# Mixture of experts in blocks: each block's rows scattered to token order as they are made, with wide loads at the end

## The chip, the cores and the metric

The kernel runs on one core of one Trainium2 chip. The metric is the time of one execution on the device, in microseconds. It is given as the median of three runs, with the lowest and the highest. All data are float32 outside the attention's split operands.

## The reference

One transformer layer: attention with a residual, then a mixture of experts with a residual. The attention is untouched by the change and is not spelled out here. Every token goes to its two best experts of eight, each weighted by its softmax score, and to a shared expert.

```python
# shapes: x (4, 1024, 128) float32, 4096 tokens; E = 8 experts, K = 2, D = 128, F = 512, FS = 256
x = x + attention(layernorm(x))           # 16 heads of 8, rotary, page-causal mask of 32 tokens
xt = layernorm(x).reshape(-1, D)
scores = softmax(xt @ gate_w.T)
topk_w, topk_i = top_k(scores, K)
combine = (one_hot(topk_i, E) * topk_w[..., None]).sum(axis=1)
a = silu(einsum('nd,edf->enf', xt, gate_k)) * einsum('nd,edf->enf', xt, up_k)
y = einsum('end,ne->nd', einsum('enf,efd->end', a, down_k), combine)
shared = silu(xt @ sh_gate) * (xt @ sh_up) @ sh_down
out = x + (y + shared)
```

## The kernel before

The tokens lie in x_all as 32 tiles (NT) of 128 tokens by 128 values, in 8 chunks (NCH) of four tiles (TC). The stages follow one another: projections, attention (16 groups of four heads), output projection and the second layer norm, routing, the shared expert together with the scatter of tokens, the expert blocks, and the combination.

Routing and scatter. DVE makes the normalised chunks xn2 (L874, double buffered), POOL keeps a copy of each in xn2_all (L568), and PE and DVE find the two best experts of each token and its two weights (top_w, L918). DVE then works out, for each token and each of its two choices, a place in a list of 71 blocks (NBLK) of 128 rows that is sorted by expert (place_u, L948). Every expert begins a new block, so some rows of some blocks belong to no token. POOL then issues 64 indirect writes (L577), one for each tile and choice: 128 rows of 512 bytes go to their places in x_scr in HBM. x_scr was cleared during the attention by six DMAs of SP (L463) from zero_sb. While POOL scatters, the other engines compute the shared expert.

Blocks. SP waits until all 64 writes have landed (L492). For each block m it loads 128 rows of x_scr into xb (L486, two buffers), once block m - 2 has been turned (s_bx), and stores the block's result from yb to y_scr (L490, two buffers) once ACT has copied it (s_by). Slot m of PE is: gate and up products of block m (L1223, L1224, 512 columns each), turn of block m + 1 (L1216), the four down products of block m - 2 (L1237), and the four turns of the activation of block m - 1 (L1229). ACT does silu(m) (L698), the copy of the turned block m + 1 (L692), and the copy-out of block m - 2 from PSUM to yb (L703). DVE does the product (L969) and the copy of the turned activation (L973). All engines run the slots in counted loops of two slots each, and a register holds the expert's number.

Combination. When all blocks are stored, POOL issues 64 indirect reads (L585), one for each tile and choice, of 128 rows each from y_scr into y_got. For each tile that has arrived DVE multiplies it by the token's weight and adds it to x_all (L996, 64 instructions), and SP stores each chunk of four tiles (L514).

All DMAs of SP go through one queue (hardware_dynamic on the page) and those of POOL through another (software_dynamic); both are served by the core's 16 DMA engines. The order on each engine is written out by hand. A wait stops whatever is behind it on that engine.

Of the kernel before, what the change touches and what calls it, by code (L numbers as in the profile page):

```python
# [7 lines left out]
F32 = mybir.dt.float32  # L8
# [27 lines left out]
EPS = 1e-5  # L36
SCALE = 1.0 / float(np.sqrt(D))
# [103 lines left out]
def build(nc, x, wq, w_down, wk_up, wv_up, wo, gate_w, gate_k, up_k, down_k, sh_gate, sh_up, sh_down,  # L141
# [5 lines left out]
    x_scr = nc.dram_tensor("x_scr", (PLACES, E), F32).ap()  # L147
    y_scr = nc.dram_tensor("y_scr", (PLACES, E), F32).ap()
    m_scr = nc.dram_tensor("m_scr", (NG, 2, 3, HG * W), BF16).ap()

    with ExitStack() as ctx:
# [16 lines left out]
        zero_sb = sb("zero_sb", [P, E])  # L168
# [60 lines left out]
        xn2_all = view(NT * E, (NT, E))  # L229
# [46 lines left out]
        b_exp = sb("b_exp", [1, NBLK], I32)  # L276

# [73 lines left out]
        s_bl = [sem(f"block_loaded{i}") for i in range(2)]  # L351
# [10 lines left out]
        s_bo = [sem(f"block_stored{i}") for i in range(2)]  # L362
        s_yg = [sem(f"outputs_gathered{n}") for n in range(NCH)]
# [15 lines left out]
        def _(sp):  # L379
# [139 lines left out]
        def _(pool):  # L519
# [7 lines left out]
            pool.memset(zero_sb[:], 0.0).then_inc(s_z, 1)  # L527
# [63 lines left out]
        def _(act):  # L591
# [98 lines left out]
            def block_t(m, par):  # L690
                act.wait_ge(s_bx, m + 1)
                act.activation(xb_t[:, par], ps[0][:, 0:P], ACT.Copy).then_inc(s_bt, 1)  # L692

            def block_silu(m, par):
                act.wait_ge(s_bg, m + 1)
                if not (isinstance(m, int) and m < 2):
                    act.wait_ge(s_ba, m - 1)
                act.activation(b_silu[:, par], ps[1 + par][:], ACT.Silu).then_inc(s_bs, 1)  # L698
# [6 lines left out]
            def slot(m, par, lap):  # L705
                block_silu(m, par)
                if not (isinstance(m, int) and m + 1 >= NBLK):
                    block_t(m + 1, 1 - par)
                if not (isinstance(m, int) and m < 2):
                    block_y(m - 2, par, lap - 1)  # L710

            act.sem_inc(s_by, 1)
            block_t(0, 0)
            for m in range(2):
                slot(m, m, 0)
            with act.Fori(1, NBLK // 2) as p:
                for par in range(2):
                    slot(p * 2 + par, par, p)
            slot(NBLK - 1, 0, NBLK // 2)
            block_y(NBLK - 2, 1, (NBLK - 2) // 2)  # L720
            block_y(NBLK - 1, 0, (NBLK - 1) // 2)


        @block.vector
        def _(dve):
# [192 lines left out]
            chain(dve.tensor_tensor(top_w[:], top_va[:, :, 0:2], over(e_sum[:].unsqueeze(2), 2), ALU.mult))  # L918
# [47 lines left out]
            def block_act(m, par):  # L966
                dve.wait_ge(s_bs, m + 1)
                dve.wait_ge(s_bu, m + 1)
                dve.tensor_tensor(b_act[:, par], b_silu[:, par], ps[3 + par][:], ALU.mult).then_inc(s_ba, 1)  # L969

            def block_act_t(m, par):
                dve.wait_ge(s_bp, m + 1)
                dve.tensor_copy(b_act_t[:, par], ps[5 + par][:]).then_inc(s_bc, 1)  # L973

            def slot(m, par):
                block_act(m, par)
                if not (isinstance(m, int) and m < 1):
                    block_act_t(m - 1, 1 - par)

            for m in range(2):  # L980
                slot(m, m)
            with dve.Fori(1, NBLK // 2) as p:
                for par in range(2):
                    slot(p * 2 + par, par)
            slot(NBLK - 1, 0)
            block_act_t(NBLK - 1, 0)
# [321 lines left out]
```

## Time and profile before

| | us |
|---|---|
| median of 3 runs | 1010.26 (1009.93 to 1013.68) |
| profiled execution, whole time | 1011.12 |
| its span (first to last instruction) | 1009.2 |
| granted TensorE clock over the span | 0.886 |
| attention, roughly | 125 to 530 |
| tokens' indirect writes beside the shared expert | 598 to 682 |
| expert blocks | 683 to 916 |
| indirect reads, weighted adds and output stores | 916 to 1009 |

How to read it: the span is what the profile's times refer to, and the whole time is 1.9 us more. Busy is the time in which an engine executes an instruction. A row of the chain gives a start, a length and the instruction or transfer that the next one waited for. Durations of one instruction are those of the profiled execution. The granted clock is in parts of 2.4 GHz.

### The profile page before, as it was taken

What the parts mean: (1) busy time and instruction counts of PE and PEld (TensorE: products, weight loads), DVE (VectorE), ACT (ScalarE), POOL (GpSimd) and SP (SyncE); (2) the same over time, 40 slices, a digit from 0 to 9 for tenths busy, and PEclk for the clock granted to TensorE, in tenths of its full rate; (3) what the DMA queues carried; (4) which work ended last, traced back from release to release, by engine and by line L of the source; (5) the groups of instructions that cost most, each with busy time, mean ns of one, the idle gap of its engine ahead of it and who ended that gap; (6) DMA issues with size and microseconds to landing.
All of it is one profiled execution on the core that took longest, in us unless ns stands there. A gap on an engine that the chain in (4) does not pass through costs nothing.

```text
span 1009.2 us, 16255 instructions
## 1 busy us (share of the span) xinstructions
PE 734.4 (73%) x4993; PEld 358.8 (36%) x4994; DVE 610.4 (60%) x1063; ACT 467.5 (46%) x952; POOL 224.6 (22%) x303
## 2 busy tenths in 40 slices
PE   1872598888888888888885759508999999992000
PEld 0430122222222222222224735304666666661000
DVE  4794889999999999999806663202444444441122
ACT  1342177777777777777772314202333333330000
POOL 1574111111111111111100127770000000004775
PEclk9996599999999999999998569858999999996555
DMA  6124102222222212222110001111111111111322
GB/s 173 38 92 154 63 2 67 66 67 67 66 67 67 66 51 63 67 66 67 35 33 0 1 11 52 52 52 32 41 42 40 41 42 42 42 39 36 82 71 70
DMA packets 61278, 56.15 MB, mean 56 GB/s; under 512 B 9069, under 2 KB 52261, under 8 KB 61228
## 3 DMA queue, kind: packets, MB, share of 16 engines
q1 hardware_dynamic: 57132, 47.10, 15.9%
q0 software_dynamic: 4096, 8.40, 2.9%
q8 instruction: 29, 0.48, 0.2%
q14 instruction: 21, 0.17, 0.1%
HBM read 33.19 MB, written 22.34 MB: 55 GB/s over the span
## 4 chain that ended last, share of the span: by engine, by line
PE 44%; DVE 25%; POOL 14%; issue 9%; ACT 4%; DMA 3%; POOLq 0%; DVEq 0%; SPq 0%; ACTq 0%
DVE mx L822 19%; PE ps L1094 8%; PE ps L1223 6%; PE ps L1237 6%; PE ps L1224 6%; POOL arena L585 6%; POOL x_scr L577 6%; PE ps L1080 5%; ACT arena L639 3%; PE ps L1048 3%; PE ps L1229 3%; PE ps L1065 2%; POOL w_arena L541 2%; DMA k_scr<-arena 1%; POOL arena L533 1%
## 5 line engine op out<-in xcount | busy, mean ns | idle before, releaser
L822 DVE TENSOR_REDUCE mx<-ps 128x2 f32<-128x1024 f32 (+3 forms) x352 | 341.2, 1024 | 25.9 <-PE ps L1048 25.7
L639 ACT ACTIVATE arena<-ps 128x512 f32<-128x512 f32 x576 | 300.2, 605 | 78.3 <-PE ps L1080 76.7
L1048 PE MATMUL ps<-arena 48*128 48x512 bf16 (+4 forms) x768 | 165.0, 344 | 42.4 <-DVE mx L822 28.1
L1080 PE MATMUL ps<-arena 51*128 51x512 bf16 (+4 forms) x768 | 177.8, 331 | 21.0 <-ACT arena L639 18.9
L1094 PE MATMUL ps<-arena,v_all 128*9 128x512 f32 (+3 forms) x1536 | 155.6, 492 | 10.1 <-ACT arena L639 10.0
L585 POOL DMA_INDIRECT arena<-y_scr,place_u x64 | 64.8, 1012 | 257.5 <-DMA y_scr<-arena 238.3
L969 DVE TENSOR_TENSOR arena<-arena,ps 128x512 f32<-128x512 f32 x71 | 48.8, 687 | 121.2 <-PE ps L1224 121.2
L1080 PEld LDWEIGHTS ps<-arena 63*128 63x128 bf16 (+1 forms) x768 | 51.5, 95 | 133.9 <-ACT arena L639 110.6
L552 POOL CAST m_part<-m_neg 16x128 bf16<-16x128 f32 x32 | 8.9, 280 | 352.9 <-DVE m_neg L832 352.9
L973 DVE COPY arena<-ps 128x512 f32<-128x512 f32 x71 | 49.1, 691 | 48.7 <-PE ps L1229 48.7
L1048 PEld LDWEIGHTS ps<-arena 63*128 63x128 bf16 (+1 forms) x768 | 49.1, 95 | 82.0 <-DVE mx L822 59.0
L698 ACT ACTIVATE arena<-ps 128x512 f32<-128x512 f32 x71 | 42.4, 597 | 75.5 <-PE ps L1223 75.5
L1237 PEld LDWEIGHTS ps<-w_arena,arena 128*128 128x128 f32 x568 | 69.1, 192 | 22.3 <-issue 22.3
L1237 PE MATMUL ps<-w_arena,arena 128*128 x568 | 75.2, 275 | 1.8 <-DVE arena L973 1.8
L1223 PE MATMUL ps<-w_arena,arena 128*128 x142 | 75.6, 614 | 1.1 <-ACT arena L692 1.0
L1224 PE MATMUL ps<-w_arena,arena 128*128 x142 | 73.4, 599 | 0.0
L577 POOL DMA_INDIRECT x_scr<-arena,place_u x64 | 62.5, 977 | 41.3 <-issue 41.3
L996 DVE SCALAR_TENSOR_TENSOR x_all<-arena,top_w,x_all 128x128 f32<-128x128 f32 x64 | 17.5, 345 | 74.4 <-DMA arena<-y_scr,place_u 74.4
L1094 PEld LDWEIGHTS ps<-arena,v_all 128*9 128x9 f32 x1536 | 26.1, 89 | 66.0 <-issue 44.9
L692 ACT ACTIVATE arena<-ps 128x128 f32<-128x128 f32 x71 | 19.7, 277 | 64.2 <-PE ps L1216 64.2
L1216 PE MATMUL ps<-ident,arena 128*128 128x128 f32 x71 | 19.7, 277 | 37.5 <-DMA arena<-x_scr 37.5
L703 ACT ACTIVATE arena<-ps 128x128 f32<-128x128 f32 x71 | 19.7, 277 | 50.7 <-PE ps L1237 50.7
(141 smaller groups left out, 757.3 us busy)
## 6 DMA issues: line engine op xcount, KB each, us to landing
arena<-x_scr SPq DMA_DIRECT2D x71, 64.0 KB, 1.8
y_scr<-arena SPq DMA_DIRECT2D x71, 64.0 KB, 1.5
x_scr<-zero_sb SPq DMA_DIRECT2D x5, 768.0 KB, 8.0
q_scr<-arena SPq DMA_DIRECT2D x8, 384.0 KB, 3.4
k_scr<-arena SPq DMA_DIRECT2D x8, 384.0 KB, 3.9
arena<-q_scr SPq DMA_DIRECT2D x32, 96.0 KB
arena<-k_scr SPq DMA_DIRECT2D x32, 96.0 KB
arena<-q_scr SPq DMA_DIRECT2D x32, 64.0 KB
```

Of the source, the lines that this page charges most:

```text
L577: pool.indirect_dma_start(x_scr, bass.IndirectOffsetOnAxis(ap=place_u[i][:, t:t + 1], axis=0), xn2_all[:, t], None, bounds_check=PLACES - ...
L585: pool.indirect_dma_start(y_got[:, i, t], None, y_scr, bass.IndirectOffsetOnAxis(ap=place_u[i][:, t:t + 1], axis=0), bounds_check=PLACES - ...
L639: act.activation(prob[:, rr % 3, j:j + len(prs), 0:w], ps[4 + n % 3][:, 0:len(prs) * w].rearrange("p (j t) -> p j t", t=w), ACT.Exp, scale ...
L822: ins = dve.tensor_reduce(dst[:, :, r:r + n_r, qt % TC], two[:, :, at:at + n_r * w].rearrange("p h (a w) -> p h a w", w=w), AX.X, ALU.max)
L969: dve.tensor_tensor(b_act[:, par], b_silu[:, par], ps[3 + par][:], ALU.mult).then_inc(s_ba, 1)
L973: dve.tensor_copy(b_act_t[:, par], ps[5 + par][:]).then_inc(s_bc, 1)
L1048: ins = pe.matmul(banks[:, 2 * (n % 2) + h, at:at + w], q_op[i % 3][HALF_ROWS * h:HALF_ROWS * h + rows, r, qt * P:qt * P + P], k_op[i % 3] ...
L1080: ins = pe.matmul(ps[4 + n % 3][:, a * w + at:a * w + at + sw], k_op[i % 3][HALF_ROWS * h:HALF_ROWS * h + rows, pr, kt * P:kt * P + P], q_ ...
L1094: ins = pe.matmul(o_ps[32 * j:32 * j + D + 1, W - w:W], v_all[:, i, kt, j * (D + 1):(j + 1) * (D + 1)], prob[:, rr % 3, j, at:at + w], sta ...
L1223: pe.matmul(ps[1 + par][:], xb_t[:, par], wg_sb[:, e], start=True, stop=True).then_inc(s_bg, 1)
L1224: pe.matmul(ps[3 + par][:], xb_t[:, par], wu_sb[:, e], start=True, stop=True).then_inc(s_bu, 1)
L1237: ins = pe.matmul(ps[7][:, 0:E], b_act_t[:, par, c * P:c * P + P], wd_sb[:, e, c], start=(c == 0), stop=(c == F // P - 1))
```

## The change

- A row of x_scr has 130 values in place of 128 (ROW = E + 2): the token's 128 values, the row number in the output list as a float (choice times 4096 plus token), and the weight. POOL copies each xn2 chunk twice, into the halves of `rows` for the two choices, and fills the row numbers once; DVE writes the weights there. The clears write 1.0e6 into the row number, so rows that belong to no token point outside of the list.
- y_scr has 8192 rows in token order, one for each choice and token. After each block POOL converts the block's row numbers to integers (idx_u) and scatters the block's 128 result rows into y_scr with one indirect write that skips rows outside. SP's stores of y_scr are gone.
- ACT multiplies by the row's weight in its copy-out (scale taken from xb).
- xb has four buffers in place of two. SP loads block m after the copy-out of block m - 4 (s_by) and after its indices have been taken (s_bi).
- At the end SP waits for the last two scatters and loads y_got with 16 plain DMAs of four tiles each; DVE adds them with 16 additions of 512 columns, and SP stores each chunk after them.
- The counted loops of the blocks are written out on every engine, with constant addresses; the buffers of the inner activations move from the arena to the space of v_all. The order of work in PE's, ACT's and DVE's slots is as it was.

The diff without its context lines, and without renamed semaphores and slots that are only written out:

```diff
@@ -34,6 +34,8 @@
+ROW = E + 2
+NOWHERE = 1.0e6
@@ -144,8 +146,8 @@
-    x_scr = nc.dram_tensor("x_scr", (PLACES, E), F32).ap()
-    y_scr = nc.dram_tensor("y_scr", (PLACES, E), F32).ap()
+    x_scr = nc.dram_tensor("x_scr", (PLACES, ROW), F32).ap()
+    y_scr = nc.dram_tensor("y_scr", (TOP * B * T, E), F32).ap()
@@ -226,17 +228,18 @@
-        xn2_all = view(NT * E, (NT, E))
+        rows = view(TOP * NT * ROW, (TOP * NT, ROW))
-        xb = view(2 * E, (2, E))
+        xb = view(4 * ROW, (4, ROW))
-        b_silu = view(2 * F, (2, F))
-        b_act = view(2 * F, (2, F))
-        b_act_t = view(2 * F, (2, F))
-        yb = view(2 * E, (2, E))
+        spare = v_all[:].rearrange("p a b c -> p (a b c)")
+        b_silu = view(2 * F, (2, F), start=0, of=spare)
+        b_act = view(2 * F, (2, F), of=spare)
+        b_act_t = view(2 * F, (2, F), of=spare)
+        yb = view(2 * E, (2, E), of=spare)
@@ -458,10 +465,10 @@
-                    sp.wait_ge(s_z, 3)
+                    sp.wait_ge(s_z, 5)
-                             zero_sb[:].unsqueeze(1).to_broadcast([P, m1 - m0, E])).then_inc(s_xz, 16)
+                             zero_sb[:].unsqueeze(1).to_broadcast([P, m1 - m0, ROW])).then_inc(s_xz, 16)
@@ -482,35 +489,22 @@
-            def block_in(m, par):
-                sp.dma_start(xb[:, par], x_scr[bass.ds(m * P, P), :]).then_inc(s_bl[par], 16)
-            def block_out(m, par):
-                sp.wait_ge(s_by, m + 2)
-                sp.dma_start(y_scr[bass.ds(m * P, P), :], yb[:, par]).then_inc(s_bo[par], 16)
+            for m in range(NBLK):
+                if m >= 4:
+                    sp.wait_ge(s_by, m - 3)
+                    sp.wait_ge(s_bi, m - 3)
+                sp.dma_start(xb[:, m % 4], x_scr[m * P:m * P + P, :]).then_inc(s_bl[m % 4], 16)
+            y_v = y_scr.rearrange("(i n p) e -> i p n e", i=TOP, p=P)
-                sp.sem_inc(s_bo[par], 1)
-                block_in(par, par)
-            def slot(m, par):
-                sp.wait_ge(s_bx, m + 1)
-                block_in(m + 2, par)
-                if not (isinstance(m, int) and m < 2):
-                    block_out(m - 2, par)
-            slot(0, 0)
-            slot(1, 1)
-            slot(2, 0)
-            with sp.Fori(1, (NBLK - 3) // 2) as p:
-                for par in (1, 0):
-                    slot(p * 2 + (1 if par else 2), par)
-            for m in range(NBLK - 4, NBLK):
-                block_out(m, m % 2)
+                sp.wait_ge(s_bo[par], 16 * ((NBLK + 1 - par) // 2))
-                sp.wait_ge(s_c2, TC * (n + 1))
+                for i in range(TOP):
+                    sp.dma_start(y_got[:, i, n * TC:n * TC + TC], y_v[i, :, n * TC:n * TC + TC]).then_inc(s_yg[n], 16)
+            for n in range(NCH):
+                sp.wait_ge(s_c2, n + 1)
@@ -562,29 +558,42 @@
-            with pool.Fori(0, B) as b:
-                for half in range(2):
-                    own_wait(s_xn2, b * 2 + half + 1)
-                    pool.tensor_copy(xn2_all[:, bass.ds((b * 2 + half) * TC, TC)],
-                                     xn2[:, half].rearrange("p (t e) -> p t e", e=E)).then_inc(s_xk, 1)
+            for n in range(NCH):
+                pool.wait_ge(s_xn2, n + 1)
+                if n == 0:
+                    pool.iota(rows[:, :, E], pattern=[[P, TOP * NT]], base=0, channel_multiplier=1,
+                              allow_small_or_imprecise_dtypes=True).then_inc(s_ri, 1)
+                src = xn2[:, n % 2].rearrange("p (t e) -> p t e", e=E)
+                pool.tensor_copy(rows[:, n * TC:n * TC + TC, 0:E], src)
+                pool.tensor_copy(rows[:, NT + n * TC:NT + n * TC + TC, 0:E], src).then_inc(s_xk, 1)
+            pool.wait_ge(s_ri, 1)
+            pool.wait_ge(s_rw, 2)
-                                            xn2_all[:, t], None, bounds_check=PLACES - 1).then_inc(s_xs, 16)
-            for par in range(2):
-                pool.wait_ge(s_bo[par], 16 * ((NBLK + 1 - par) // 2) + 1)
-            for t in range(NT):
-                for i in range(TOP):
-                    pool.indirect_dma_start(y_got[:, i, t], None, y_scr,
-                                            bass.IndirectOffsetOnAxis(ap=place_u[i][:, t:t + 1], axis=0),
-                                            bounds_check=PLACES - 1).then_inc(s_yg[t // TC], 16)
+                                            rows[:, i * NT + t], None, bounds_check=PLACES - 1).then_inc(s_xs, 16)
+            def block_indices(m):
+                pool.wait_ge(s_bl[m % 4], 16 * (m // 4 + 1))
+                if m >= 4:
+                    pool.wait_ge(s_bo[m % 2], 16 * ((m - 4) // 2 + 1))
+                pool.tensor_copy(idx_u[:, m % 4:m % 4 + 1], xb[:, m % 4, E:E + 1]).then_inc(s_bi, 1)
+            block_indices(0)
+            for m in range(NBLK):
+                if m + 1 < NBLK:
+                    block_indices(m + 1)
+                pool.wait_ge(s_bi, m + 1)
+                pool.wait_ge(s_by, m + 1)
+                pool.indirect_dma_start(y_scr, bass.IndirectOffsetOnAxis(ap=idx_u[:, m % 4:m % 4 + 1], axis=0),
+                                        yb[:, m % 2], None, bounds_check=TOP * B * T - 1,
+                                        oob_is_err=False).then_inc(s_bo[m % 2], 16)
@@ -687,38 +696,28 @@
...
+            def block_y(m):
+                act.wait_ge(s_bd, m + 1)
+                if m >= 2:
+                    act.wait_ge(s_bo[m % 2], 16 * (m // 2))
+                act.activation(yb[:, m % 2], ps[7][:, 0:E], ACT.Copy, scale=xb[:, m % 4, E + 1:E + 2]).then_inc(s_by, 1)
...
-            def block_y(m, par, lap):
-                act.wait_ge(s_bd, m + 1)
-                act.wait_ge(s_bo[par], lap * 16 + 1)
-                act.activation(yb[:, par], ps[7][:, 0:E], ACT.Copy).then_inc(s_by, 1)
...
+                if m + 1 < NBLK:
+                    block_t(m + 1)
+                if m >= 2:
+                    block_y(m - 2)
@@ -915,7 +914,10 @@
-            chain(dve.tensor_tensor(top_w[:], top_va[:, :, 0:2], over(e_sum[:].unsqueeze(2), 2), ALU.mult))
+            dve.wait_ge(s_xk, NCH)
+            for i in range(TOP):
+                dve.tensor_tensor(rows[:, i * NT:i * NT + NT, E + 1], top_va[:, :, i], e_sum[:],
+                                  ALU.mult).then_inc(s_rw, 1)
@@ -963,38 +965,32 @@
...
+                dve.wait_ge(s_yg[n], 16 * TOP)
+                dve.tensor_tensor(x_all[:, n * TC:n * TC + TC], y_got[:, 0, n * TC:n * TC + TC],
+                                  x_all[:, n * TC:n * TC + TC], ALU.add).then_inc(s_c1, 1)
+            add_first(0)
-                dve.wait_ge(s_yg[n], 16 * TOP * TC)
-                for i, s_c in enumerate((s_c1, s_c2)):
-                    for t in range(n * TC, n * TC + TC):
-                        if i == 1:
-                            dve.wait_ge(s_c1, t + 1)
-                        dve.scalar_tensor_tensor(x_all[:, t], y_got[:, i, t], top_w[:, t, i:i + 1], x_all[:, t],
-                                                 ALU.mult, ALU.add).then_inc(s_c, 1)
+                if n + 1 < NCH:
+                    add_first(n + 1)
+                dve.wait_ge(s_c1, n + 1)
+                dve.tensor_tensor(x_all[:, n * TC:n * TC + TC], y_got[:, 1, n * TC:n * TC + TC],
+                                  x_all[:, n * TC:n * TC + TC], ALU.add).then_inc(s_c2, 1)
@@ -1207,58 +1203,48 @@
...
-            def block_turn(m, par, lap):
-                pe.wait_ge(s_bl[par], lap * 16 + 16)
...
+            def block_turn(m):
+                pe.wait_ge(s_bl[m % 4], 16 * (m // 4 + 1))
...
+                pe.transpose(ps[0][:, 0:P], xb[:, m % 4, 0:E], ident[:]).then_inc(s_bx, 1)
...
+            def block_down(m, e):
+                pe.wait_ge(s_bc, m + 1)
+                if m >= 1:
+                    pe.wait_ge(s_by, m)
...
-                pe.wait_ge(s_by, m + 1)
...
+                if m + 1 < NBLK:
+                    block_turn(m + 1)
+                if m >= 2:
+                    block_down(m - 2, expert(m - 2))
+                if m >= 1:
+                    block_act_turn(m - 1)
```

## Rows read from the trace of the kernel before

**Rows 1.** Part 1 of the page: busy time, share, instructions
```profile
PE 734.4 (73%) x4993; PEld 358.8 (36%) x4994; DVE 610.4 (60%) x1063; ACT 467.5 (46%) x952; POOL 224.6 (22%) x303
```

**Rows 2.** Table of stretches: length, engines' busy time, PEclk, DMA share, GB/s
```profile
260.00:480.00 220.00, 196.44 (x1757) 63.57 (x1753) 199.42 (x252) 172.21 (x331) 23.69 (x68) 1.00 0.23 65
600.00:680.00 80.00, 42.56 (x184) 26.79 (x184) 15.71 (x23) 17.34 (x21) 61.02 (x63) 0.78 0.15 52
684.00:914.00 230.00, 227.84 (x1199) 153.68 (x1198) 97.21 (x142) 81.45 (x212) 0.00 (x0) 0.99 0.14 39
916.00:1009.00 93.00, 0.00 (x0) 0.00 (x0) 17.53 (x64) 0.19 (x1) 64.80 (x64) 0.51 0.25 68
```

**Rows 3.** Queries by line: durations min/median/max in ns, first and last start
```profile
L577 POOL DMA_INDIRECT x_scr<-arena,place_u x64: 972/972/1217, 598.6 to 679.3; - x64
...
L585 POOL DMA_INDIRECT arena<-y_scr,place_u x64: 1006/1010/1118, 918.6 to 1001.6; - x64
...
L962 DVE TENSOR_TENSOR x_all<-ps,x_all x8: 692/692/693, 604.0 to 646.2; 128x512 f32 x8
...
L568 POOL COPY arena<-arena x8: 610/613/678, 556.1 to 575.9; 128x512 f32 x8
...
L380 SPq DMA_DIRECT2D x_all<-in_L_attn_x_dram x1: 900/900/900, 0.8 to 0.8; - x1
...
DMA to landing us min/median/max: 6.5/6.5/6.5
```

**Rows 4.** Chain of waits at the end: start us, us, what
```profile
914.72 1.17 PE ps L1237 x8
...
915.91 0.29 ACT arena L703
...
916.22 1.54 DMA y_scr<-arena
...
1001.60 2.64 DMA arena<-y_scr,place_u
```

**Rows 5.** One slot of the block stage in order of time: start, length, instruction
```profile
803.22 1.02 PE L1223 MATMUL ps<-w_arena,arena 128*128 x2
...
804.94 0.27 PE L1216 MATMUL ps<-ident,arena 128*128 128x128 f32 x1
...
805.05 1.06 PE L1237 MATMUL ps<-w_arena,arena 128*128 x8
...
805.94 0.60 PE L1229 MATMUL ps<-ident,arena 128*128 128x128 f32 x4
...
806.14 0.28 ACT L703 ACTIVATE arena<-ps 128x128 f32<-128x128 f32 x1 [0.62 <-PE ps L1237]
...
806.38 0.63 PE L1223 MATMUL ps<-w_arena,arena 128*128 x1
```

**Rows 6.** Chain of waits at the start of the block stage
```profile
679.34 2.24 DMA x_scr<-arena,place_u
...
681.67 1.74 DMA arena<-x_scr
683.42 0.14 issue
```

**Rows 7.** Table of stretches: loads of x_all, and a clear of x_scr
```profile
4.00:10.00 6.00, 0.00 (x0) 0.00 (x0) 0.00 (x0) 0.00 (x0) 0.97 (x3) 1.00 1.05 297
388.00:392.00 4.00, 3.90 (x32) 1.18 (x34) 3.65 (x5) 2.91 (x6) 0.00 (x0) 1.00 0.70 219
```

**Rows 8.** Part 5 of the page: costliest groups, ACT in the blocks
```profile
L698 ACT ACTIVATE arena<-ps 128x512 f32<-128x512 f32 x71 | 42.4, 597 | 75.5 <-PE ps L1223 75.5
...
L703 ACT ACTIVATE arena<-ps 128x128 f32<-128x128 f32 x71 | 19.7, 277 | 50.7 <-PE ps L1237 50.7
```

**Rows 9.** Part 6 of the page: DMA issues, KB, us to landing
```profile
arena<-x_scr SPq DMA_DIRECT2D x71, 64.0 KB, 1.8
```

More of the change, by code:

```diff
@@ L350, in build @@
         s_xs = sem("tokens_scattered")
-        s_bl = [sem(f"block_loaded{i}") for i in range(2)]
+        s_rw = sem("row_weights_ready")
+        s_ri = sem("row_indices_ready")
+        s_bl = [sem(f"block_loaded{i}") for i in range(4)]
+        s_bi = sem("block_indices_ready")
         s_bx = sem("block_turned")
@@ L361, in build @@
         s_by = sem("block_out_copied")
-        s_bo = [sem(f"block_stored{i}") for i in range(2)]
-        s_yg = [sem(f"outputs_gathered{n}") for n in range(NCH)]
+        s_bo = [sem(f"block_scattered{i}") for i in range(2)]
+        s_yg = [sem(f"outputs_loaded{n}") for n in range(NCH)]
         s_c1 = sem("first_expert_added")
@@ L687, in _, with block_t @@
                     act.activation(silu[:, s % 2], ps[s % 2][:], ACT.Silu).then_inc(s_si, 1)
-            def block_t(m, par):
+            def block_t(m):
                 act.wait_ge(s_bx, m + 1)
-                act.activation(xb_t[:, par], ps[0][:, 0:P], ACT.Copy).then_inc(s_bt, 1)
-            def block_silu(m, par):
+                act.activation(xb_t[:, m % 2], ps[0][:, 0:P], ACT.Copy).then_inc(s_bt, 1)
+            def block_y(m):
[3 more added lines that the diff above has]
+                act.activation(yb[:, m % 2], ps[7][:, 0:E], ACT.Copy, scale=xb[:, m % 4, E + 1:E + 2]).then_inc(s_by, 1)
+            block_t(0)
+            for m in range(NBLK):
                 act.wait_ge(s_bg, m + 1)
-                if not (isinstance(m, int) and m < 2):
+                if m >= 2:
                     act.wait_ge(s_ba, m - 1)
-                act.activation(b_silu[:, par], ps[1 + par][:], ACT.Silu).then_inc(s_bs, 1)
-            def block_y(m, par, lap):
-                act.wait_ge(s_bd, m + 1)
-                act.wait_ge(s_bo[par], lap * 16 + 1)
-                act.activation(yb[:, par], ps[7][:, 0:E], ACT.Copy).then_inc(s_by, 1)
[L705 to L721, printed above, removed]
+                act.activation(b_silu[:, m % 2], ps[1 + m % 2], ACT.Silu).then_inc(s_bs, 1)
+                if m + 1 < NBLK:
+                    block_t(m + 1)
+                if m >= 2:
+                    block_y(m - 2)
+            block_y(NBLK - 2)
+            block_y(NBLK - 1)
         @block.vector
@@ L963, in _, with block_act_t @@
                                   x_all[:, bass.ds(n * TC, TC)], ALU.add).then_inc(s_sa, 1)
-            def block_act(m, par):
+            def block_act_t(m):
+                dve.wait_ge(s_bp, m + 1)
+                dve.tensor_copy(b_act_t[:, m % 2], ps[5 + m % 2]).then_inc(s_bc, 1)
+            for m in range(NBLK):
                 dve.wait_ge(s_bs, m + 1)
                 dve.wait_ge(s_bu, m + 1)
-                dve.tensor_tensor(b_act[:, par], b_silu[:, par], ps[3 + par][:], ALU.mult).then_inc(s_ba, 1)
@@ L971, in block_act_t @@
[L971 to L984, printed above, removed]
@@ L1209, in expert @@
             def expert(m):
-                return pe.value_load(b_exp[0:1, bass.ds(m, 1)], min_val=0, max_val=NE - 1)
-            def block_turn(m, par, lap):
-                pe.wait_ge(s_bl[par], lap * 16 + 16)
-                if not (isinstance(m, int) and m < 1):
+                return pe.value_load(b_exp[0:1, m:m + 1], min_val=0, max_val=NE - 1)
+            def block_turn(m):
+                pe.wait_ge(s_bl[m % 4], 16 * (m // 4 + 1))
+                if m >= 1:
                     pe.wait_ge(s_bt, m)
-                pe.transpose(ps[0][:, 0:P], xb[:, par], ident[:]).then_inc(s_bx, 1)
@@ L1218, in block_hidden, with block_act_turn @@
-            def block_hidden(m, par):
+                pe.transpose(ps[0][:, 0:P], xb[:, m % 4, 0:E], ident[:]).then_inc(s_bx, 1)
+            def block_act_turn(m):
+                pe.wait_ge(s_ba, m + 1)
+                for c in range(F // P):
+                    ins = pe.transpose(ps[5 + m % 2][:, c * P:c * P + P], b_act[:, m % 2, c * P:c * P + P], ident[:])
+                ins.then_inc(s_bp, 1)
+            def block_down(m, e):
+                pe.wait_ge(s_bc, m + 1)
+                if m >= 1:
+                    pe.wait_ge(s_by, m)
+                for c in range(F // P):
+                    ins = pe.matmul(ps[7][:, 0:E], b_act_t[:, m % 2, c * P:c * P + P], wd_sb[:, e, c],
+                                    start=(c == 0), stop=(c == F // P - 1))
+                ins.then_inc(s_bd, 1)
@@ L1219, in block_hidden @@
+            pe.wait_ge(s_sa, NCH + 1)
+            pe.wait_ge(s_be, 1)
+            block_turn(0)
+            for m in range(NBLK):
                 e = expert(m)
                 pe.wait_ge(s_bt, m + 1)
-                if not (isinstance(m, int) and m < 2):
+                if m >= 2:
                     pe.wait_ge(s_ba, m - 1)
-                pe.matmul(ps[1 + par][:], xb_t[:, par], wg_sb[:, e], start=True, stop=True).then_inc(s_bg, 1)
-                pe.matmul(ps[3 + par][:], xb_t[:, par], wu_sb[:, e], start=True, stop=True).then_inc(s_bu, 1)
@@ L1226, in block_act_turn @@
-            def block_act_turn(m, par):
-                pe.wait_ge(s_ba, m + 1)
-                for c in range(F // P):
-                    ins = pe.transpose(ps[5 + par][:, c * P:c * P + P], b_act[:, par, c * P:c * P + P], ident[:])
-                ins.then_inc(s_bp, 1)
-            def block_down(m, par):
-                e = expert(m)
-                pe.wait_ge(s_bc, m + 1)
-                pe.wait_ge(s_by, m + 1)
-                for c in range(F // P):
-                    ins = pe.matmul(ps[7][:, 0:E], b_act_t[:, par, c * P:c * P + P], wd_sb[:, e, c],
-                                    start=(c == 0), stop=(c == F // P - 1))
-                ins.then_inc(s_bd, 1)
@@ L1241, in slot @@
-            def slot(m, par, lap):
-                block_hidden(m, par)
-                if not (isinstance(m, int) and m + 1 >= NBLK):
-                    block_turn(m + 1, 1 - par, lap + par)
-                if not (isinstance(m, int) and m < 2):
-                    block_down(m - 2, par)
-                if not (isinstance(m, int) and m < 1):
-                    block_act_turn(m - 1, 1 - par)
-            pe.wait_ge(s_sa, NCH + 1)
-            pe.wait_ge(s_be, 1)
-            block_turn(0, 0, 0)
@@ L1253, in _ @@
-            for m in range(2):
-                slot(m, m, 0)
-            with pe.Fori(1, NBLK // 2) as p:
-                for par in range(2):
-                    slot(p * 2 + par, par, p)
-            slot(NBLK - 1, 0, NBLK // 2)
-            block_down(NBLK - 2, 1)
-            block_act_turn(NBLK - 1, 0)
-            block_down(NBLK - 1, 0)
+                pe.matmul(ps[1 + m % 2], xb_t[:, m % 2], wg_sb[:, e], start=True, stop=True).then_inc(s_bg, 1)
+                pe.matmul(ps[3 + m % 2], xb_t[:, m % 2], wu_sb[:, e], start=True, stop=True).then_inc(s_bu, 1)
```

22 lines of the change are left out of this document (16 added, 6 removed).

## The prediction

> **What bounds the kernel now.** I read the busy shares on the page first [rows 1]: PE, the busiest engine, is at 73%, so the kernel is a string of stages with different limits, and the second reading is a table of stages [rows 2]. Its columns are the length, the busy time of each engine, the granted TensorE clock, the DMA share and GB/s. From 260 to 480 us (attention) DVE and PE are both about 90% busy; the change leaves that code alone. From 600 to 680 us POOL is busy, from 684 to 914 PE is busy 227.84 of 230 us, and from 916 to 1009 PE does nothing and POOL is busy 64.80 us. The queries by line, third, name POOL's work [rows 3]: 64 indirect writes to x_scr, first and last start 598.6 and 679.3, so 1.28 us from one to the next (they stay), and 64 indirect reads of y_scr, from 918.6 to 1001.6, so 1.317 us from one to the next, of which 1.01 is the instruction.
>
> The fourth view is the chain of waits at the end [rows 4]. The last block's result is copied out by ACT from 915.91 to 916.20, stored from 916.22, and then POOL's gathers follow one another up to 1001.60; the last one lands at 1004.24 and the span ends at 1009.2. From the last y copy to the end are 93.0 us, set by the number of POOL's instructions and not by bytes (68 GB/s in that stretch).
>
> The fifth view is one slot of the block stage in order of time [rows 5], since the change puts a new wait there. PE's starts are: gate and up 803.22, turn of the next block 804.94, down 805.05, turn of the activation 805.94, next gate 806.38. These are 1.72 + 0.11 + 0.89 + 0.44 = 3.16 us without a gap. The stage's 230 us over 71 slots would be 3.24, with slower slots at both ends; I take 3.17 for the steady ones.
>
> **Part 1, the tail: what goes.** The 93.0 us after the last y copy go as they stand; nothing else runs under them.
>
> **Part 2, the tail: what takes its place.** (a) One indirect write, the last block's. From the landing that released POOL, 916.22 + 1.54 = 917.76 [rows 4], to its start at 918.6 [rows 3] are 0.84 us; from the start of an indirect write to its landing 2.24 [rows 6]. Together 3.1. (b) SP issues 16 plain loads of 256 KB, 4.19 MB in 512-byte pieces, 0.1 us after the landing (679.34 + 2.24 to 681.67 [rows 6]). The nearest rows are the loads of x_all at the start, 1.05 MB each with the same layout: the first landed 6.5 us after its issue [rows 3], and from 4 to 10 us both run with the engines full (share 1.05) at 297 GB/s [rows 7]. I take 290. The first one's bytes need 3.6 of its 6.5 us, which leaves 2.9 fixed. (c) The eight output stores, 2.1 MB, share the 16 engines. The loads are all issued early (16 short issues), so the stores queue behind them: 6.3 MB in all, 21.7 us, plus 2.9 = 24.6. (d) DVE: 16 adds of 128x512. The nearest is the add into x_all at L962, 0.69 us [rows 3]: 11 us in all against 14.5 us in which the loads arrive, so hidden. New tail 3.1 + 0.1 + 24.6 = 27.8 us; gain 65.2.
> Bounds: if the stores overlapped the loads wholly, 14.5 + 2.9, two adds of 0.7 and a store's landing of 1.5 [rows 4] give 20.3, so 4 us better. At 219 GB/s, the rate while a clear of x_scr runs [rows 7], 6.3 MB take 28.8 us, so 7 us worse.
> The trace gives 297 GB/s for queued loads of 1 MB. The Trainium skill (DMA: Bandwidth & Descriptors, Rules for kernel authors) asks for at least 1 MiB a DMA for the full rate, and these are of 256 KB; its section Measured gives 138 GB/s for 64 KB taken alone, and at that rate, as an estimate, the bytes would take 46 us instead of 22.
>
> **Part 3, the block stage: a new cycle.** Today SP loads block m+2 once block m has been turned, up to two slots ahead of its use, and PE shows no gap [rows 5]. In the changed kernel block m goes into the buffer of block m-4, whose weight column is read by ACT's copy-out of block m-4, so SP waits for that copy (s_by at m-3). ACT makes it in slot m-2, after PE's down of block m-4, and PE wants block m in slot m-1. Behind PE's turn of block m stands the down of block m-3, whose copy-out releases load m+1: a closed cycle, one lap a slot. Its steps:
> - turn of a block to the start of ACT's copy-out: 804.94 to 806.14, 1.20 us [rows 5]. That is for queued work: down alone takes 1.09 from its start (805.05) to ACT's [rows 5], and 1.19 where PE had waited (914.72 to 915.91 [rows 4]). So I take 1.30.
> - the copy: 0.28 (L703 [rows 8]). With a per-partition scale it has no row. Bounds are 0.28, the same shape, and 0.60, the 128x512 one (L698 [rows 8]); I take 0.28, the row of its size.
> - to the issue of the next DMA: 0.02 (916.20 to 916.22 [rows 4], a constant address, as all are now).
> - landing: median 1.8 [rows 9], and 1.74 for the first, alone [rows 6]. The rows become 520 bytes at a pitch of 520. No row has that; bounds are 1.74 and the 2.64 of an indirect read [rows 4]. I take 1.9, the plain load's and 0.1 for longer pieces.
> - landing to PE: 0.14 [rows 6].
> Sum 3.64 us against 3.17, for the turns of blocks 4 to 70, 67 of them: 67 x 0.47 = +31.5 us. ACT and DVE have more idle time than PE there (81.45 and 97.21 busy of 230 [rows 2]) and follow.
> The Trainium skill bears on two of these terms, and the trace on neither. ScalarE: Activation LUTs, What ACT_TABLE_LOAD costs, says that each per-partition pointer operand adds about 93 ns to an activation: as an estimate 67 x 0.09 = 6 us more. DMA: Bandwidth & Descriptors, How a descriptor splits into AXI transactions, says that a piece which doesn't start on a 256-byte boundary fetches bytes that it doesn't use, which speaks against rows of 520 bytes; no row here shows its price.
>
> **Part 4, POOL and SP inside the blocks.** Each slot gives POOL a copy of one column (under 0.61, which is the 128x512 copy [rows 3]) and one indirect write of 0.97 after 0.84 from its release: 2.4 us at most, below 3.17, and covered. Block m's copy-out waits until the scatter of block m-2, from the same half of yb, has landed: 0.84 + 2.24 = 3.1 us after that block's copy, against almost two slots, 7.0 us. The cost is nothing while a scatter lands within that. If the cover went, ACT's next silu and with it PE would stand behind the wait. POOL's index copy for block m+1 waits for a scatter issued slots earlier, and SP's wait for s_bi is met long before. SP's 71 stores go. The loops are written out: PE has no gap between slots to save.
>
> **Part 5, before the blocks.** POOL copies each xn2 chunk twice, 8 chunks, 0.61 us more for each [rows 3], and fills the indices ahead of the first. DVE's chunk n waits for the copy of chunk n-2. Only for the first ones is POOL's copy close behind; I take 0.4 us. DVE's top_w becomes two small products ahead of the place chain, +0.2. The clears of x_scr grow from 512 to 520 bytes a row under attention, where DVE and PE are the busy ones. +0.6 in all; bounds 0 and 8 x 0.61 = 5.
>
> **Sum.** Span 1009.2 - 65.2 + 31.5 + 0.6 = 976.1. The profiled execution took 1011.12 us, 1.9 more than its span, so 978.0. The median of the runs, 1010.26, is 0.9 under that execution, and where I chose between ends (a scale that costs nothing) the unknown lies on the slow side: 978 to 979. I forecast 979.
>
> **The rivals.**
> A. The load is never late, since SP's wait is met earlier than I read it. The slot stays 3.17 and the time is 1010.3 - 65.2 + 0.6 = 946. For it: two slots of slack today. Against it: 1.20 + 0.28 + 1.74 = 3.22 us exceed the slot before any latency is counted.
> B. Slower: in the blocks a load shares the 16 engines with a scatter and 520-byte rows, and lands as late as an indirect read, 2.64 [rows 4]. The cycle is 3.64 + 0.74 = 4.38, +81 us, and the time 1010.3 - 64.6 + 81 = 1027. It decides from a landing of about 2.4 us (a slot of 3.17 + 64.6 / 67 = 4.13). Against it: today's loads follow a store of equal size and have a median of 1.8, and the scatter starts after the load. Between the two lies a result within 0.5%.
> C. The change doesn't do what the wide loads promise: they land one after another, 2.9 + 0.9 us each, and 16 take 61 us. The tail is 3.2 + 61 and some 3 for the last chunk, 67: 1010.3 - 26 + 32 = 1016. Against it: at the start both loads of x_all share the full engines (1.05 [rows 7]).
> D. The clock. PE would be busy about 3.1 of 3.64 us, 85%, in pieces. With 196.44 of 220 us busy in pieces attention is granted 1.00; with 42.56 of 80 the shared experts get 0.78 [rows 2]. At the lower level, 1.2 GHz, a slot is 2 x 3.1 = 6.2 us and the time 1010.3 - 64.6 + 203 = 1149.
>
> **How the numbers follow.** The forecast (the load cycle) has 0.75, A 0.10, B 0.05, a place between forecast and B 0.05, C 0.03, D 0.02. The forecast's own range is 3.46 to 3.85 us a slot (-12, +14) and a tail 4 better to 7 worse: 964 to 1000. Reaching a little to A and to B gives 953 to 1003. A measurement of this kernel can tell about 0.5% from no change. Faster by more: 0.75 + 0.10 = 0.85. Within: 0.05. Slower by more: B, C and D, 0.10.
>
> **What would show it.** In the profile after: PE waits at the turn of a block for a DMA into xb, 0.4 to 0.5 us in nearly every slot, some 30 us in all, with turns 3.64 us apart (part 3); y copies of 0.28 and loads landing in 1.9 us, or which of them is longer. After the last block's indirect write no other, a DMA share near 1 and about 290 GB/s, and 28 us from the last y copy to the end (parts 1 and 2). No wait of ACT for a scatter (part 4). The first indirect write of tokens within 1 us of 598.6 (part 5). I am wrong if the turns stay 3.2 apart, if loads land in 2.4 or more, or if the tail moves its bytes at half that rate.

## The result and the profile after

The changed kernel takes 1028.61 us, the median of three runs (1027.08 to 1029.97), against 1010.26. The ratio is 1.0177, 95% interval 1.0153 to 1.0201, which does not hold 1: it is slower by 1.8%. The profiled execution took 1027.08 us, its span is 1025.3.

Page of the changed kernel, parts 1, 5 and 6. L594 is the scatter of a block, L707 ACT's copy-out, L1212 PE's turn of the next block.

```profile
PE 763.0 (74%) x4993; PEld 358.2 (35%) x4993; DVE 604.5 (59%) x1016; ACT 474.1 (46%) x952; POOL 248.3 (24%) x392
...
L594 POOL DMA_INDIRECT y_scr<-v_all,idx_u x71 | 69.3, 976 | 235.5 <-ACT v_all L707 227.3
...
L707 ACT ACTIVATE v_all<-ps,arena 128x128 f32<-128x128 f32 x71 | 26.1, 368 | 101.1 <-PE ps L1225 101.1
...
L1212 PE MATMUL ps<-ident,arena 128*128 128x128 f32 x71 | 23.3, 329 | 54.3 <-DMA arena<-x_scr 51.0
...
arena<-x_scr SPq DMA_DIRECT2D x71, 65.0 KB, 1.8
arena<-y_scr SPq DMA_DIRECT2D x16, 256.0 KB, 5.2
```

L703's 277 ns in [rows 8] have become 368 at L707. PE waits at the turn: 51.0 us are put down to its matmul there, and the weight load ahead of it waits as well. A row's load into xb lands in 1.8 us as before [rows 9].

Table of stretches, columns as in [rows 2]: attention, the block stage, the tail.

```profile
260.00:480.00 220.00, 196.61 (x1763) 63.72 (x1763) 199.46 (x253) 172.19 (x332) 23.74 (x68) 1.00 0.23 65
...
684.00:998.00 314.00, 259.09 (x1203) 153.06 (x1203) 97.84 (x142) 87.56 (x211) 81.71 (x139) 0.99 0.11 29
999.00:1025.00 26.00, 0.00 (x0) 0.00 (x0) 10.34 (x16) 0.00 (x0) 0.98 (x1) 0.53 0.88 242
```

Attention is as it was, 196.61 us of PE in 220. The block stage had PE busy 227.84 of 230 us; now it has 259.09 of 314. The clock stays at 0.99. (PE's larger busy sum is no new work: both traces have 284 gate and up products, 71 turns of a block, 568 down products and 284 turns of the activation.)

Chain of waits in the middle of the block stage: start us, us, what.

```profile
823.72 1.79 DMA arena<-x_scr
825.50 0.04 issue
825.55 0.33 PE ps L1212
825.88 0.53 issue
826.40 1.17 PE ps L1225 x8
827.57 0.02 issue
827.60 0.38 ACT v_all L707
827.97 0.02 issue
827.99 1.87 DMA arena<-x_scr
```

This is one lap of the cycle of part 3, with nothing else in it: load 1.79, 0.04 to PE, turn 0.33, 0.53 in which PE waits for nothing that the profile shows, down products 1.17, ACT's copy 0.38, 0.02 to the next load. From 823.72 to 827.99 are 4.27 us. The starts of the turns of blocks 4 to 70 have a median distance of 4.34 us and a mean of 4.45; for the same 66 distances before, both are 3.18.

Chain at the end, SP's DMA issues in order of time (start, length, count), and two stretches of the tail in the columns of [rows 2].

```profile
998.52 0.38 ACT v_all L707
...
999.72 2.12 DMA y_scr<-v_all,idx_u
1001.84 0.02 issue
1001.85 0.37 SPq L505
```

```profile
1001.85 12.76 SPq L505 DMA_DIRECT2D arena<-y_scr  x16
1014.66 6.63 SPq L508 DMA_DIRECT2D out_dram<-x_all  x8
```

```profile
1003.00:1008.00 5.00, 0.00 (x0) 0.00 (x0) 0.69 (x1) 0.00 (x0) 0.00 (x0) 0.50 0.89 260
1008.00:1024.00 16.00, 0.00 (x0) 0.00 (x0) 9.65 (x15) 0.00 (x0) 0.00 (x0) 0.50 1.14 310
```

The tail runs from the end of the last copy-out, 998.52 + 0.38 = 998.90, to 1025.3: 26.4 us where it was 93.0 [rows 2, 4]. From the release to POOL's start are 0.82 us and the scatter lands in 2.12. From 1008 to 1024 the DMA engines are full (1.14) at 310 GB/s. SP needs 12.76 us to issue its 16 loads, 0.8 us each on average, so the first output store is issued only at 1014.66.

So the two spans differ by three pieces. The stage from the first load of x_scr to the last copy-out was 681.67 to 916.20, 234.5 us, and is 679.62 to 998.90, 319.3: +84.8. The tail: -66.6. The first load starts 2.05 us earlier. Together +16.1 = 1025.3 - 1009.2.

### The profile page after: what moved, and what is told of

Its sections match the earlier page's. It is cut to its first block, busy times and chain, and to the rows that moved or that the text cites. A ratio compares the mean times of both kernels' runs of the same rounds, so it can differ in the third digit from the quotient of the medians.

```text
span 1025.3 us, 15365 instructions
## 1 busy us (share of the span) xinstructions
PE 763.0 (74%) x4993; PEld 358.2 (35%) x4993; DVE 604.5 (59%) x1016; ACT 474.1 (46%) x952; POOL 248.3 (24%) x392
## 4 chain that ended last, share of the span: by engine, by line
PE 33%; DVE 24%; DMA 16%; issue 10%; ACT 6%; POOL 6%; SPq 3%; DVEq 0%; POOLq 0%; ACTq 0%
DVE mx L821 18%; DMA arena<-x_scr 12%; PE ps L1090 8%; PE ps L1225 8%; POOL x_scr L578 5%; PE ps L1076 4%; ACT arena L648 3%; PE ps L1044 3%; ACT v_all L707 2%; PE ps L1212 2%; SPq L427 2%; PE ps L1061 2%; DMA k_scr<-arena 2%; SPq L505 1%; PE ps L1161 1%
## 5 line engine op out<-in xcount | busy, mean ns | idle before, releaser
L821 DVE TENSOR_REDUCE mx<-ps 128x2 f32<-128x1024 f32 (+3 forms) x352 | 341.2, 1024 | 25.6 <-PE ps L1044 25.4
L648 ACT ACTIVATE arena<-ps 128x512 f32<-128x512 f32 x576 | 300.2, 604 | 76.3 <-PE ps L1076 74.7
L970 DVE COPY v_all<-ps 128x512 f32<-128x512 f32 x71 | 49.1, 691 | 133.5 <-PE ps L1217 133.5
L594 POOL DMA_INDIRECT y_scr<-v_all,idx_u x71 | 69.3, 976 | 235.5 <-ACT v_all L707 227.3
L975 DVE TENSOR_TENSOR v_all<-v_all,ps 128x512 f32<-128x512 f32 x71 | 48.8, 688 | 121.4 <-PE ps L1238 121.4
L1225 PE MATMUL ps<-w_arena,v_all 128*128 x568 | 81.7, 287 | 38.3 <-issue 36.5
L1225 PEld LDWEIGHTS ps<-w_arena,v_all 128*128 128x128 f32 x568 | 68.9, 191 | 52.1 <-issue 52.1
L1237 PE MATMUL ps<-w_arena,arena 128*128 x142 | 75.0, 611 | 1.0 <-ACT arena L701 1.0
L714 ACT ACTIVATE v_all<-ps 128x512 f32<-128x512 f32 x71 | 42.4, 597 | 69.6 <-PE ps L1237 69.6
L1238 PE MATMUL ps<-w_arena,arena 128*128 x142 | 73.8, 602 | 0.0
L707 ACT ACTIVATE v_all<-ps,arena 128x128 f32<-128x128 f32 x71 | 26.1, 368 | 101.1 <-PE ps L1225 101.1
L701 ACT ACTIVATE arena<-ps 128x128 f32<-128x128 f32 x71 | 19.7, 278 | 98.4 <-PE ps L1212 98.4
L1212 PE MATMUL ps<-ident,arena 128*128 128x128 f32 x71 | 23.3, 329 | 54.3 <-DMA arena<-x_scr 51.0
L1212 PEld LDWEIGHTS ps<-ident,arena 128*128 128x128 f32 x71 | 10.0, 141 | 110.6 <-DMA arena<-x_scr 70.7
```

Source lines behind the costliest of these rows:

```text
L594: pool.indirect_dma_start(y_scr, bass.IndirectOffsetOnAxis(ap=idx_u[:, m % 4:m % 4 + 1], axis=0), yb[:, m % 2], None, bounds_check=TOP * B ...
L648: act.activation(prob[:, rr % 3, j:j + len(prs), 0:w], ps[4 + n % 3][:, 0:len(prs) * w].rearrange("p (j t) -> p j t", t=w), ACT.Exp, scale ...
L821: ins = dve.tensor_reduce(dst[:, :, r:r + n_r, qt % TC], two[:, :, at:at + n_r * w].rearrange("p h (a w) -> p h a w", w=w), AX.X, ALU.max)
L970: dve.tensor_copy(b_act_t[:, m % 2], ps[5 + m % 2]).then_inc(s_bc, 1)
L1212: pe.transpose(ps[0][:, 0:P], xb[:, m % 4, 0:E], ident[:]).then_inc(s_bx, 1)
L1225: ins = pe.matmul(ps[7][:, 0:E], b_act_t[:, m % 2, c * P:c * P + P], wd_sb[:, e, c], start=(c == 0), stop=(c == F // P - 1))
```

## The experiments

All ratios are to runs of the kernel before on the same chip as the experiment. Their median was 1009.87 us for eight buffers, the wait alone, the register with four buffers and the copy-out without the weight, and 1009.73 us for the other four. The changed kernel itself was not run again beside them.

**Eight row buffers.** The edit lets a load wait for the copy-out eight blocks back in place of four. Only sizes and buffer numbers change; xb moves to v_all's space, where there is room.

```diff
+NXB = 8
-        xb = view(4 * ROW, (4, ROW))
+        xb = view(NXB * ROW, (NXB, ROW), of=spare)
...
-                if m >= 4:
-                    sp.wait_ge(s_by, m - 3)
-                    sp.wait_ge(s_bi, m - 3)
-                sp.dma_start(xb[:, m % 4], x_scr[m * P:m * P + P, :]).then_inc(s_bl[m % 4], 16)
+                if m >= NXB:
+                    sp.wait_ge(s_by, m - NXB + 1)
+                    sp.wait_ge(s_bi, m - NXB + 1)
+                sp.dma_start(xb[:, m % NXB], x_scr[m * P:m * P + P, :]).then_inc(s_bl[m % NXB], 16)
```

> The changed kernel with eight row buffers in place of four, so block m's load waits for the copy-out of block m-8. Theory (the load waits for the copy-out four blocks back, and this closes a cycle of 4.3 us a slot): the cycle now spans five slots and stops to bind, turns come 3.2 us apart, and 66 slots of the measured 4.45 lose 1.25 us each, 82 us: about 946 us. Rival (scatters by POOL in the blocks slow PE's loop or the loads by themselves): slots stay near 4.4 us and the time near 1028. Rival (written-out loops cost issue time on PE): slots of 3.5 or more with no wait for a DMA, 968 or more.

Measured: 941.9 us (940.87 to 942.5), ratio 0.9318 (0.9292 to 0.9343). Query by line of its block turn (L1213), and two stretches of it:

```profile
L1213 PE MATMUL ps<-ident,v_all x71: 272/273/447, 683.5 to 904.9; 128*128 128x128 f32 x71
...
  issue: 54.8, 71
  DMA v_all<-x_scr: 37.7, 1
```

```profile
684.00:914.00 230.00, 227.24 (x1206) 153.60 (x1206) 97.97 (x142) 87.82 (x212) 82.09 (x140) 0.99 0.14 39
919.00:939.00 20.00, 0.00 (x0) 0.00 (x0) 10.35 (x16) 0.00 (x0) 0.00 (x0) 0.50 1.11 307
```

PE waited for a load once, at the first block. Turns are 3.16 us apart, mean 3.158 over the last 66, and PE is busy 227.24 of 230 us while POOL scatters in every slot (82.09 us busy). So scatters, 520-byte rows and written-out loops cost PE nothing as long as its loads are early; the late load costs all of it. 66 x (4.447 - 3.158) = 85 us, and 1028.6 - 941.9 = 86.7. That xb also moved to another place in SBUF was not run by itself; the added wait in the kernel before, below, moves nothing and gives the long slots.

**Five row buffers.** The same edit with NXB = 5.

> The changed kernel with five row buffers in place of four, the least that gives the lap a second slot. Theory: the lap of about 4.34 us is then spread over two slots, 2.2 us each, below PE's 3.16, so turns come 3.16 us apart and the time is that of eight buffers, about 942 us; late landings of 3.3 us, some seven of them, are covered as well (4.34 + 1.5 is under 6.3). Rival (the lap is longer than it looks, for instance through the index copies of POOL): slots between 3.2 and 4.3, over 950 us.

Measured: 941.17 us (940.76 to 945.99), ratio 0.9335 (0.9299 to 0.9371), turns 3.16 us apart from block 4 on. One buffer more gives the lap a second slot, and that is enough.

**The wait alone, in the kernel before.** SP's part of the blocks is written out and one wait is added; all else is the kernel before.

```diff
             def slot(m, par):
                 sp.wait_ge(s_bx, m + 1)
+                if m >= 2:
+                    sp.wait_ge(s_by, m)
                 block_in(m + 2, par)
...
-            slot(0, 0)
-            slot(1, 1)
-            slot(2, 0)
-            with sp.Fori(1, (NBLK - 3) // 2) as p:
-                for par in (1, 0):
-                    slot(p * 2 + (1 if par else 2), par)
+            for m in range(NBLK - 2):
+                slot(m, m % 2)
```

> The kernel before, with one wait added: SP issues the load of block m+2 only after ACT has copied out block m-2 (its own loop written out for that). No scatter in the blocks, 512-byte rows, no weight. Theory (the late load alone makes the long slots): turns of blocks wait for their loads, about 4.2 to 4.4 us a slot instead of 3.17, 67 x 1.1 = 75 us more, about 1085 us. Rival (scatter traffic or the 520-byte rows make them): under 1020 us.

Measured: 1094.46 us (1094.17 to 1094.74), ratio 1.083 (1.0802 to 1.0859), 84.6 us above its own runs of before. The mean distance of the turns is 4.40 us. In order of time (start, length, instruction):

```profile
796.34 0.33 PE L1214 MATMUL ps<-ident,arena 128*128 128x128 f32 x1
...
797.29 1.15 PE L1235 MATMUL ps<-w_arena,arena 128*128 x8 [0.63 <-issue]
...
798.49 0.28 ACT L701 ACTIVATE arena<-ps 128x128 f32<-128x128 f32 x1 [1.51 <-PE ps L1235]
798.84 0.32 SPq L486 DMA_DIRECT2D arena<-x_scr  x1
...
799.35 1.12 PE L1221 MATMUL ps<-w_arena,arena 128*128 x2 [0.47 <-issue]
...
801.16 0.27 PE L1214 MATMUL ps<-ident,arena 128*128 128x128 f32 x1
...
801.70 1.15 PE L1235 MATMUL ps<-w_arena,arena 128*128 x8 [0.26 <-issue]
```

The turn at 796.34 had waited for its load. The down products behind it have 0.63 us of issue ahead of them and the next gate 0.47, and this slot lasts 4.83 us. The load goes out at 798.84, when the copy-out that began at 798.49 is done; it is in time for the turn at 801.16. The slot behind that turn has a gap of 0.26 ahead of its down products and lasts 3.9. So the slots alternate between 4.8 and 3.9 us, and their mean is close to the changed kernel's 4.45. With no scatter, no weight and 512-byte rows, one late load makes the block stage as long.

**The expert's number kept in a register.** PE reads it once a block, for gate and up, and holds it for the down products two slots later.

```diff
             for m in range(NBLK):
-                e = expert(m)
+                e = experts[m] = expert(m)
...
                 if m >= 2:
-                    block_down(m - 2, expert(m - 2))
+                    block_down(m - 2, experts.pop(m - 2))
```

> The changed kernel in which PE keeps the expert's number of block m in a register from slot m to slot m+2, so no register load stands between the turn and the down products. Theory (the 0.5 to 0.7 us of issue between a turn that had to wait and the first down product is the reading of the register): the lap shrinks from 4.45 to about 3.85, 66 x 0.6 = 39 us less, about 990 us. Rival (the gap is what any product behind a late turn pays): 1028 us, no change.

Measured: 982.92 us (979.96 to 985.91), ratio 0.9734 (0.9696 to 0.9773). Chain of waits, one lap:

```profile
828.47 1.78 DMA arena<-x_scr
830.25 0.04 issue
830.29 0.33 PE ps L1212
830.62 1.04 PE ps L1225 x8
831.66 0.02 issue
831.69 0.38 ACT v_all L707
832.06 0.02 issue
832.08 1.74 DMA arena<-x_scr
```

828.47 to 832.08 is 3.61 us. The 0.53 us of issue are gone and the down products take 1.04 in place of 1.17. The median distance of the turns falls from 4.34 to 3.64, 0.1 more than was expected of it. The read was in the kernel before too, in the same place; there PE still had queued products to execute while its sequencer read the number (the read starts at 803.3, while the gate products that began at 803.22 [rows 5] run). In the changed kernel it starts at 825.5, together with the turn that had waited, and nothing is queued behind that turn.

**The same with eight buffers.**

> Eight row buffers, and PE keeps the expert's number in a register for its down products. Theory (the register load costs only where PE has run dry and its queue is empty): with eight buffers PE never runs dry, so this gives nothing, 942 us as without. Rival (it costs on every slot): 3.16 falls below 3.1 and the time to about 938.

Measured: 942.52 us (941.3 to 944.45), ratio 0.9338 (0.9307 to 0.9368): nothing, with turns 3.16 us apart as without. The read costs only where the queue of PE is empty.

**Without the weight.** ACT's copy-out without its scale; the kernel leaves out the multiplication by the routing weights.

```diff
-                act.activation(yb[:, m % 2], ps[7][:, 0:E], ACT.Copy, scale=xb[:, m % 4, E + 1:E + 2]).then_inc(s_by, 1)
+                act.activation(yb[:, m % 2], ps[7][:, 0:E], ACT.Copy).then_inc(s_by, 1)
```

> The changed kernel with ACT's copy-out without the per-partition weight; this leaves the multiplication by the routing weights out, and the waits as they are. Theory (the copy-out is on the lap, and the pointer operand makes it 0.37 instead of 0.28 us): 66 x 0.09 = 6 us less, about 1022.5 us, with the copy at 277 ns. Rival (the copy-out is not on the lap): 1028.6 us.

Measured: 1027.2 us (1024.78 to 1031.6), ratio 1.0179 (1.0141 to 1.0217). The time settles nothing: the 1022.5 expected is not reached, and 1028.6 lies inside the interval. Part 5 of its page has the copy-out:

```profile
L707 ACT ACTIVATE v_all<-ps 128x128 f32<-128x128 f32 x71 | 19.7, 277 | 101.4 <-PE ps L1225 101.4
```

It takes 277 ns again, and the median distance of the turns is 4.25 us against 4.34, the 0.09 expected. The profiled execution has ten slots of more than 4.8 us and the changed kernel's has seven, so its mean distance falls by 0.05 only (4.40 against 4.45), 3 us in all: less than the four times differ among themselves.

**A plain store in place of the scatter.** The kernel leaves out the token order: block results stand in y_scr in block order.

```diff
-                pool.indirect_dma_start(y_scr, bass.IndirectOffsetOnAxis(ap=idx_u[:, m % 4:m % 4 + 1], axis=0),
-                                        yb[:, m % 2], None, bounds_check=TOP * B * T - 1,
-                                        oob_is_err=False).then_inc(s_bo[m % 2], 16)
+                pool.dma_start(y_scr[m * P:m * P + P, :], yb[:, m % 2]).then_inc(s_bo[m % 2], 16)
```

> The changed kernel, four buffers, with POOL's indirect write of each block replaced by a plain write of the same rows to consecutive places, so the output rows stand in block order (token order is left out). Theory (the scatter is covered and adds nothing to the slot; the few slots of 5.6 us come from instruction fetches in the way of a load, which the written-out loops bring): same slots, median 4.3, some seven long ones still, 1024 to 1030 us. Rival (the scatters lengthen landings): median falls by 0.1 or more or the long slots go, 1018 or less.

Measured: 1028.91 us (1024.44 to 1032.53), ratio 1.02 (1.0158 to 1.0241). Median distance 4.33, and six long slots. The scatter is covered.

The long slots are something else. The chain of waits of the changed kernel around one, and the DMA queues and issues in that slot (queue: packets, MB, share; issue: KB, us to landing):

```profile
849.70 1.92 DMA arena<-x_scr
...
854.11 3.40 DMA arena<-x_scr
857.51 0.04 issue
...
860.00 1.83 DMA arena<-x_scr
```

```profile
q8 instruction: 1, 0.02, 1.5%
...
arena<-x_scr SPq DMA_DIRECT2D x1, 65.0 KB, 3.4
```

Loads before and after land in 1.92 and 1.83 us, this one in 3.40, while one instruction fetch of 0.02 MB passes. Of the seven slots over 4.8 us, six have a fetch in them and loads of 2.4 to 3.4 us; the seventh directly follows such a slot. A fetch alone is not enough: of the 15 loads into xb that have one beside them in time, these six take 2.4 to 3.4 us and the other nine 1.7 to 1.9. No load without one takes over 2.1. In this part of the trace the instruction queues moved 20 packets, in that of the kernel before one. The late-load kernel, whose PE, ACT and DVE still run counted loops, has three, no load over 2.1 us and no slot over 4.9. That the fetch delays the load is what these coincidences say; no run took the fetches away alone, and why nine loads are not delayed stays open.

**Output stores issued by ACT, with eight buffers.** The eight stores of L514 before move to ACT's queue, behind its last copy-out.

> Eight row buffers, and the eight output stores issued by ACT, so they need not wait until SP has issued its 16 loads. Theory (the tail is bound by bytes, 6.3 MB at about 300 GB/s, and the engines are full from the fourth microsecond on): tail of 25 to 26 us in place of 26.4, so 941 to 942 us. Rival (the stores' late start is what ends the tail): 3 us or more less, 939 or below.

Measured: 942.81 us (941.66 to 943.41), ratio 0.9335 (0.9307 to 0.9363), against 0.9318 (0.9292 to 0.9343) with SP's stores: no gain. Its stretch of the tail, beside the one of the eight-buffer kernel above (1.11, 307 GB/s):

```profile
919.00:939.00 20.00, 0.00 (x0) 0.00 (x0) 10.35 (x16) 0.00 (x0) 0.00 (x0) 0.50 1.01 287
```

The stores start sooner and the loads end later; the bytes are the same. From the last copy-out to the end are 27.0 us, against 25.9 with SP's stores, where 25 to 26 were expected.

## Why the prediction was wrong

The forecast was 979 us, in a range of 953 to 1003, and faster; it measured 1028.61 and slower.

1. Parts 1 and 2, the tail: right. 27.8 us were forecast, 26.4 measured. The 3.1 us of the last scatter measured 0.82 + 2.12, and 290 GB/s measured 310 once the queues were full. One step of it was not as said: the loads are not 16 short issues. They keep SP for 12.76 us, and the stores start behind them at 1014.66. This costs nothing that the runs show, since stores issued earlier, by ACT, gain nothing.

2. Part 3, the mechanism: right. A late load closes a cycle through the copy-out four blocks back; it is the chain of the profile, one added wait reproduces it in the kernel before, and one more buffer removes it. Rival A, the slot left at 3.17, was priced at 946 us; without the wait the kernel takes 941 to 942.

3. Part 3, the size: this is the step that failed, in the term "turn of a block to the start of ACT's copy-out ... I take 1.30". It measured 2.05 (825.55 to 827.60). I read it from rows in which PE's queue was full and added 0.1 for a late start. The code has a register read of the expert's number between the turn and the down products, and the sum has no term for it. In [rows 5] it has no cost, since it ran while gate and up were executed. The row at 914.72 that I took for work behind a wait hides it too: there the read stands ahead of the wait. After a wait for a load PE is empty and the read is in the open, 0.53 us, and the down products behind it take 0.13 more. Taken away, the term is 1.40 (830.29 to 831.69), the median slot 3.64 us and the time 982.9, inside the range. Over 66 slots the read is 66 x 0.70 = 46 us of the 50 by which the forecast was off. That 3.64 is also the forecast's sum is partly luck: without the read the term and the copy-out are 0.1 us longer each, and the landing and the step to PE 0.1 shorter each.

4. The other terms of the lap: landing 1.9 forecast, 1.8 measured; 0.04 in place of 0.14 to PE; copy-out 0.28 forecast, 0.37 measured. The Trainium skill (ScalarE: Activation LUTs, What ACT_TABLE_LOAD costs) states 93 ns for each per-partition operand; the profile agrees with 368 - 277 = 91. I let the nearest row decide and left these 6 us out of the sum. Rows of 520 bytes cost little at most: the median landing is 1.76 us in the two kernels with 512-byte rows and 1.81 to 1.83 in the eight others, which also differ from them in what else is moved.

5. Not forecast at all: the slots whose load lands in 2.4 us or more, 66 x (4.45 - 4.34) = 7 us. That instruction fetches of the written-out loops delay these loads is argued from coincidence, not shown by a run.

6. Rival B ended on the measured side and near the measured time (1027), but its mechanism is not what happened: landings are 1.8 us, and a plain store in place of the scatter changes nothing. A right number for a wrong reason. Its point of decision was right in terms of the slot: over 4.13 us the change loses.

7. Parts 4 and 5: POOL is covered, as said; ACT never waits for a scatter. The token scatter starts at 596.5 us in place of 598.6, so 2.1 us earlier and not 0.6 later. But it starts anywhere between 596.3 and 598.6 us in the changed kernel and its seven variants, and at 598.6 and 600.4 in the kernel before and the one with the late load, whose code up to there is the same. So an effect of this size can't be told from these runs.

8. Rival C and rival D did not occur: 310 GB/s, and a clock of 0.99 with PE busy 259 of 314 us.

The change itself is worth 6.7%, given one row buffer more (ratio 0.9335): the tail's 66.6 us were gained, and 66 slots that were each 1.27 us longer gave back 84.

## What to carry to other kernels

When new data ride in a buffer (here a weight beside the rows), the buffer is held until the last reader of the new data, so count its holders again: a ring that was deep enough for the first reader may be one short. Price a new cycle from the instructions in the code between its points, register reads included: here a full queue hid the read and an empty one did not. And when a loop's wait is on a lap, take one lap out of the chain of waits and add it up; it names the missing buffer faster than any table of busy shares.

## What was not expected of the hardware

Reading a register from SBUF costs PE 0.53 us between two products when its queue is empty, 0.7 us of the slot in all (4.34 against 3.64), and nothing when it is full (3.16 us slots with and without it). One instruction fetch of about 16 KB went along with a 65 KB load that landed in 3.4 us in place of 1.8; nine other loads with a fetch beside them landed in 1.7 to 1.9. SP took 12.76 us to issue 16 loads of 256 KB while the DMA engines were busy. PE's granted clock stayed at 0.99 with PE idle 55 of 314 us, about 0.8 in each slot.
